# Gated cross-attention block: second norm by halves, a third buffer for x plus bias, the last low probabilities ahead of o

## The edit

The second norm's statistics, reciprocal deviation, normalisation and transposes are ordered half by half; `xb` has three buffers, and GpSimd makes it ahead of the second norm's deviation; VectorE makes the last low probabilities (pair 7) ahead of the reciprocals and o of the first eight heads.

```diff
-        xb = sb("xb", [P, 2, T, D])
+        xb = sb("xb", [P, 3, T, D])
 # GpSimd
-            def second_norm_scale(b):
-                pool.wait_ge(mv2_done, 2 * b + 2)
-                pool.tensor_tensor(ve2[:], mv2[:, :, 1], ln_eps[:], ALU.add).then_inc(ve2_done, 1)
-                pool.wait_ge(ve2_done, b + 1)
-                pool.tensor_tensor(rstd2[:], ve2[:], minus_half[:], ALU.pow).then_inc(rstd2_done, 1)
+            def second_norm_scale(b, t):
+                pool.wait_ge(mv2_done, 2 * b + t + 1)
+                pool.tensor_tensor(ve2[:, t:t + 1], mv2[:, t, 1:2], ln_eps[:, t:t + 1], ALU.add).then_inc(ve2_done, 1)
+                pool.wait_ge(ve2_done, 2 * b + t + 1)
+                at_least(pool, xn2_done, 2 * (b - 1) + t + 1)
+                pool.tensor_tensor(rstd2[:, t:t + 1], ve2[:, t:t + 1], minus_half[:, t:t + 1], ALU.pow).then_inc(rstd2_done, 1)
 
             def x_with_bias(b, u):
-                at_least(pool, x1_done, 2 * (b - 1))
-                pool.tensor_tensor(xb[:, u], x_sb[:, u], b2g_rows[:].unsqueeze(1).to_broadcast([P, T, D]),
+                at_least(pool, x1_done, 2 * (b - 2))
+                pool.tensor_tensor(xb[:, b % 3], x_sb[:, u], b2g_rows[:].unsqueeze(1).to_broadcast([P, T, D]),
                                    ALU.add).then_inc(xb_done, 1)
...
                 if has(s, 1) and s > 0:
                     first_norm_scale(n)
-                if has(s, -1):
-                    second_norm_scale(m)
                 if has(s, 1):
                     x_with_bias(n, nu)
+                if has(s, -1):
+                    second_norm_scale(m, 0)
+                    second_norm_scale(m, 1)
 # TensorE
             def second_norm_transposes(b):
-                pe.wait_ge(xn2_done, 2 * b + 2)
                 at_least(pe, qsa_done, rows_to(b + 2))
-                for k in range(KC):
-                    for t in range(T):
+                for t in range(T):
+                    pe.wait_ge(xn2_done, 2 * b + t + 1)
+                    for k in range(KC):
                         mm = pe.transpose(G_X2[:, k * N + t * P:k * N + (t + 1) * P], xn2[:, t, k * P:(k + 1) * P], ident32[:])
 # VectorE
-                                         in1=xb[:, u, t, :], op0=ALU.mult, op1=ALU.add).then_inc(x1_done, 1)
+                                         in1=xb[:, b % 3, t, :], op0=ALU.mult, op1=ALU.add).then_inc(x1_done, 1)
...
-            def second_norm(b, u):
-                dve.wait_ge(rstd2_done, b + 1)
-                for t in range(T):
-                    dve.tensor_scalar(xn2[:, t, :], x1[:, u, t, :], mv2[:, t, 0:1], rstd2[:, t:t + 1],
-                                      ALU.subtract, ALU.mult).then_inc(xn2_done, 1)
+            def second_norm(b, u, t):
+                dve.wait_ge(rstd2_done, 2 * b + t + 1)
+                dve.tensor_scalar(xn2[:, t, :], x1[:, u, t, :], mv2[:, t, 0:1], rstd2[:, t:t + 1],
+                                  ALU.subtract, ALU.mult).then_inc(xn2_done, 1)
...
                 if mid:
+                    p_low(m, 7)
                     reciprocals(m, 0)
-                if mid:
                     normalise(m, 0, 0)
-                if mid:
                     normalise(m, 0, 1)
-                if mid:
-                    p_low(m, 7)
                 if mid:
                     reciprocals(m, 1)
...
                     second_norm_stats(m, mu, 0)
+                    second_norm_sums(m, 0)
                     add_mlp(m, mu, 1)
                     second_norm_stats(m, mu, 1)
-                    second_norm_sums(m)
-                if mid:
-                    second_norm(m, mu)
+                    second_norm_sums(m, 1)
+                if mid:
+                    second_norm(m, mu, 0)
+                    second_norm(m, mu, 1)
```

More of the change, by code:

```diff
@@ L1243, in second_norm_stats, with second_norm_sums @@
                 dve.bn_stats(stats2[:, t, :], x1[:, u, t, :]).then_inc(stats2_done, 1)
-            def second_norm_sums(b):
-                for t in range(T):
-                    dve.wait_ge(stats2_done, 2 * b + t + 1)
-                    apart(dve)
-                    dve.bn_aggr(mv2[:, t, :], stats2[:, t, :]).then_inc(mv2_done, 1)
-            def second_norm(b, u):
-                dve.wait_ge(rstd2_done, b + 1)
-                for t in range(T):
-                    dve.tensor_scalar(xn2[:, t, :], x1[:, u, t, :], mv2[:, t, 0:1], rstd2[:, t:t + 1],
-                                      ALU.subtract, ALU.mult).then_inc(xn2_done, 1)
+            def second_norm_sums(b, t):
+                dve.wait_ge(stats2_done, 2 * b + t + 1)
+                apart(dve)
+                dve.bn_aggr(mv2[:, t, :], stats2[:, t, :]).then_inc(mv2_done, 1)
+            def second_norm(b, u, t):
+                dve.wait_ge(rstd2_done, 2 * b + t + 1)
+                dve.tensor_scalar(xn2[:, t, :], x1[:, u, t, :], mv2[:, t, 0:1], rstd2[:, t:t + 1],
+                                  ALU.subtract, ALU.mult).then_inc(xn2_done, 1)
             def x2T_low(b, u):
```

## The computation

```python
def reference(x, ctx, ...):
    x = x + tanh(g_xattn) * xattn(layernorm(x), ctx)
    x = x + tanh(g_ffn) * ffn(layernorm(x))          # layernorm here: "second norm"

def xattn(x, y):
    q = x @ Wq + bq; k = y @ Wk + bk; v = y @ Wv + bv      # 16 heads of 16
    attn = softmax(q k^T / 4)
    out = attn @ v
    return relu(out @ W1 + b1) @ W2 + b2

def ffn(x):                                          # 8 experts, top 2
    p = softmax(max(x @ gate_W + gate_b, 1e-4))
    w = max(p, 0.1) / (sum of the two largest); 0 outside the top 2
    return sum_e w_e * (x @ expert_W[e] + expert_b[e]) / 2
```

## The kernel as it stood

| what | before |
|---|---|
| time, median of 3 runs | 1044.95 us (1044.51 to 1046.32) |
| the profiled execution: time, span | 1045.09 us, 1043.4 us |
| mean granted clock of TensorE | 0.973 |
| TensorE (PE) busy | 952.3 us, 91% |
| VectorE (DVE) busy | 859.8 us, 82% |
| ScalarE (ACT) busy | 718.2 us, 69% |
| GpSimd (POOL) busy | 624.8 us, 60% |
| chain that ended last | PE 64%, DVE 19%, issue 12%, POOL 3% |

### Profiler output for the unedited kernel

The page is one execution under the profiler, slowest core; times in us unless marked ns, Lnnn a source line. Parts: engine busy times, 40 slices in busy tenths (PEclk is TensorE's granted clock), DMA queues, the critical chain, the costliest instruction groups (busy, mean ns, idle before and its releaser), DMA issues.

```text
span 1043.4 us, 26063 instructions
## 1 busy us (share of the span) xinstructions
PE 952.3 (91%) x9410; PEld 691.7 (66%) x9410; DVE 859.8 (82%) x2134; ACT 718.2 (69%) x1517; POOL 624.8 (60%) x792
## 2 busy tenths in 40 slices
PE   2669999999999999999999999999999999999997
PEld 2456667667666766766676776667677667767763
DVE  4676888888888888888888888888888888888875
ACT  4556677767767776776777677777767777776661
POOL 4525655566765556675556667555666755566643
PEclk9667999999999999999999999999999999999999
DMA  6000000000000000000000000000000000000000
GB/s 200 14 11 4 14 24 24 24 22 14 24 15 24 24 24 21 15 25 14 24 24 24 21 14 24 14 24 24 24 21 15 24 14 25 24 12 12 11 12 21
DMA packets 17471, 24.61 MB, mean 24 GB/s; under 512 B 2798, under 2 KB 8896, under 8 KB 17344
## 3 DMA queue, kind: packets, MB, share of 16 engines
q1 hardware_dynamic: 17344, 22.94, 6.9%
HBM read 14.54 MB, written 8.39 MB: 22 GB/s over the span
## 4 chain that ended last, share of the span: by engine, by line
PE 64%; DVE 19%; issue 12%; POOL 3%; ACT 1%; DMA 1%; SPq 0%; POOLq 0%; DVEq 0%; ACTq 0%
PE g L709 19%; PE e L709 16%; PE t L892 9%; DVE p_lo L1137 4%; PE t L758 4%; PE s L843 3%; DVE acc L1154 3%; POOL rstd L359 2%; PE g L919 2%; PE s L778 2%; DVE comb L1307 2%; DVE x L1238 1%; DVE xn L1254 1%; DVE o L1188 1%; PE g L718 1%
## 5 line engine op out<-in xcount | busy, mean ns | idle before, releaser
L371 POOL TENSOR_TENSOR p_lo<-p_f,p_hi 77x512 f16<-77x512 f32 x160 | 182.9, 1158 | 223.6 <-ACT p_hi L543 223.6
L709 PE MATMUL e<-we_hi,x2T_lo 128*128 128x512 f16 x496 | 189.7, 382 | 0.0
L709 PE MATMUL e<-we_hi,x2T_hi 128*128 128x512 f16 x496 | 188.9, 381 | 0.0
L709 PE MATMUL e<-we_lo,x2T_hi 128*128 128x512 f16 x496 | 188.9, 381 | 0.0
L542 ACT ACTIVATE p_f<-t 77x512 f32<-77x512 f32 x256 | 152.2, 594 | 27.0 <-PE t L758 26.5
L543 ACT ACTIVATE p_hi<-t 77x512 f16<-77x512 f32 x256 | 152.2, 595 | 0.0
L1154 DVE SCALAR_TENSOR_TENSOR acc<-e,comb,acc 128x256 f32<-128x256 f32 x307 | 145.5, 474 | 3.0 <-PE e L709 0.7
L778 PE MATMUL s<-v_hi,p_lo 77*128 77x17 f16 x1024 | 101.1, 173 | 30.5 <-DVE p_lo L1137 24.8
L778 PEld LDWEIGHTS s<-v_hi,p_lo 77*128 77x128 f16 x1024 | 83.9, 96 | 60.4 <-DVE p_lo L1137 27.7
L1199 DVE TENSOR_REDUCE row_max<-s 128x6 f32<-128x462 f32 (+1 forms) x192 | 107.8, 576 | 10.4 <-PE s L843 10.3
L780 PE MATMUL s<-v_hi,p_hi 77*128 77x17 f16 x1024 | 99.2, 170 | 0.0
(11 more groups left out here) (189 smaller groups left out, 2994.7 us busy)
## 6 DMA issues: line engine op xcount, KB each, us to landing
x_sb<-in_x SPq DMA_DIRECT2D x32, 256.0 KB, 2.6
out<-acc SPq DMA_DIRECT2D x32, 256.0 KB, 2.0
we_f<-in_L_ffn_expert_W SPq DMA_DIRECT2D x2, 1024.0 KB, 8.3
y_sb<-in_ctx SPq DMA_DIRECT2D x32, 57.8 KB
w_f<-in_L_xattn_W SPq DMA_DIRECT2D x2, 512.0 KB
wq_f<-in_L_xattn_Wq SPq DMA_DIRECT2D x1, 256.0 KB
wkv_f<-in_L_xattn_Wk SPq DMA_DIRECT2D x1, 192.0 KB
wkv_f<-in_L_xattn_Wv SPq DMA_DIRECT2D x1, 192.0 KB
```

The costliest lines, as they stand in the source:

```text
L371: pool.tensor_tensor(p_lo[:, r].rearrange("m h n -> m (h n)"), p_f[:, r, :], p_hi[:, r].rearrange("m h n -> m (h n)"), ALU.subtract).then_ ...
L709: mm = pe.matmul(out_ap, a, c, start=(i == 0), stop=(i == n - 1))
```

## Timing with the edit

Change in run time: -3.1%.

| what | before | after |
|---|---|---|
| time, median | 1044.85 us | 1013.38 us (1012.68 to 1013.95) |
| ratio, 95% interval | | 0.9688 (0.9676 to 0.9701) |
| span of the profiled execution | 1043.4 us | 1011.0 us |

What follows compares the result with a forecast made beforehand. TensorE, busy 91% of the span, sets the pace. 1.1 us by 31 rows is 34 us, plus some 4 at the ends, less 2 for new waits: 36 us saved, so 1009 us (996 to 1028 in eight of ten cases).

Steps and rivals of the forecast that it cites:

- The second norm, forecast at 0.5 us a row: TensorE's wait for xn2, about 0.62 us in each row, goes away; counted as 0.5 us because the qsT copy follows.
- three savings: On the chain before xn2: one `bn_aggr` (0.2 us), the collision with xb (0.8 us) and one xn2 operation (0.4 us).
- The copy of the query stack (`qsT`) as the next limit: Once xn2 is early, ScalarE's copy of qsT, ending at 536.87, releases the next transposes; hence 0.5 us counted.
- The last low probabilities, forecast at 0.6 us a row: TensorE's 0.72 us wait for the last p_lo: about 0.75 us of reciprocal and o leaves its path; 0.6 us counted.
- the discount: 0.6 us counted of the 0.72 us p_lo wait, because the first scores for the maximum need o, now later.
- The ends, forecast at 4 us: Some 4 us gained at the ends of the kernel, where the long waits are, beyond the repeated rows.
- The 34 us for the rows: Gain of the second norm and the last p_lo together, 1.1 us a row by 31 rows.
- 2 us for new waits: Taken off the summed gain for waits the change might newly create, leaving 36 us.
- The strongest way to a slower time: xb falls on VectorE's h_lo, holding TensorE 1.27 us each row, 39 us in all, about 1048 us; slower had 0.05.

## Looking back

### Why the prediction was right

The kernel was forecast at 1009 us (996 to 1028) and took 1013.4 us. The main cause is that two waits of TensorE for VectorE, once in each row of the batch, went away independently: 24.8 us for the last low probabilities and 23.9 us for the normalised input of the experts fell to 0.7 and 3.6 us. With the low probabilities put first alone the kernel took 1030.6 us (15.7 us less than the kernel before beside it), with the second norm by halves alone 1029.0 us (16.8 us less), and with both but the bias sum (`xb`, x plus the gated bias) at its old place 1014.1 us (32.2 us less). The two gains add up (32.5 us), and they are the whole change.

*The second norm, forecast at 0.5 us a row.* Right in size: 16.8 us by 31 rows is 0.54 us. Its cause was spread over three savings, one of them the earlier bias sum. The runs are sharper: either the halves or the earlier bias sum removes this wait. With the low probabilities first in both, the wait was 4.8 us with the halves and the late bias sum, and 5.0 with the early bias sum and no halves. With the halves but the bias sum at its old place, the second half's normalisation still stood in the collision (1.35 us), and the time was the same as with everything (ratios 0.9686 and 0.9688); with the earlier bias sum but without the halves the kernel took 1017.2 us (ratio 0.9715, with an interval that overlaps that of 0.9688). The third buffer and the earlier bias sum, once the halves are there, bring nothing that was measured.

*The copy of the query stack (`qsT`) as the next limit.* Right: TensorE's wait for it rose from 1.3 to 7.8 us, 0.2 us a row in the steady state.

*The last low probabilities, forecast at 0.6 us a row.* The direction was right and the size near (15.7 us by 31 rows is 0.51 us), but the reason given for the discount was not: it was to be the later normalised o, and it was GpSimd's key block (`k_block`). Low probabilities that start first stretch that operation from 1.26 to 1.70 us, and the scores for the maximum wait 14.5 us for it (3.4 before); for o they waited 1.4 us in two rows. That the size came out near all the same is luck. The trace of the kernel before had the sign of it: the two operations overlapped already (the key block from 518.36 to 519.61, the low probabilities from 518.83 to 520.16), and only the order of their starts turned. With this VectorE operation made for one of its two heads only, the key block took 1.43 us and the kernel 1007.7 us.

*The ends, forecast at 4 us.* This is the term that was mis-sized: they gave 0.4 us. The longest waits of the two lines did shrink, from 5.3 to 3.3 and from 2.5 to 0.6 us, but others grew: the longest for the low part of the transposed o from 1.7 to 4.0 us, for the low part of h from 0.9 to 2.0. The first transposes of the second norm came 0.4 us earlier and the last stretch kept its 21.8 us. The 34 us for the rows less 2 us for new waits, 32 us, are what the steady state gave (32.0 us), but that they agree so closely is luck. The forecast had room for 9.4 us of new waits (0.12 us twice in each of 31 rows, and the 2 us), and TensorE's waits for the key block and for the copy of the query stack alone grew by 17.6 us (4.7 to 22.3). Against that TensorE's busy time fell by 7.2 us (952.3 to 945.1), which the forecast did not have; where that comes from no run shows.

*The strongest way to a slower time: the earlier bias sum falls on the low part of h (`h_lo`).* In the change it happened in one early row (1.45 us) and then missed by about 0.2 us in each later row, and the threat was real. No step of the forecast says why the bias sum should clear it, so that it did is luck. With the low probabilities back behind o, everything else as changed, it happened in nearly every row: the low part of h took 1.45 us instead of 0.43, TensorE waited 29.0 us for it (0.96 us a row, where the forecast priced this at 1.27), and the kernel took 1059.4 us, 13.1 us slower than before. The order of the low probabilities pays twice in this kernel: 15.7 us by itself, and by keeping the bias sum clear of the low part of h.

### What to carry to other kernels

When two engines collide inside their instructions, moving one of them moves the collision; look in the trace for what will lie under it at the new place, and at the margin in time, before trusting the move. Where one of several savings on a chain already brings it under what the waiting engine needs, the others buy little or nothing and may cost: here the halves alone did it, and the early bias sum was harmless only thanks to another part of the change. When an operation is made to start first, price what it will delay on the other engine.

### What the runs showed of the hardware

The long instructions of VectorE beside GpSimd are one instruction standing still until the other engine's ends. The normalisation began 0.08 us after the bias sum and the pair of them lasted 1.67 us, where 0.73 us is their time without it; the low part of h beside the bias sum ended at 537.65, 0.28 us after the bias sum's end at 537.37; the low probabilities beside the key block took 1.33 us for 0.69 alone. The sum over experts on VectorE, which reads PSUM, keeps its time throughout, beside GpSimd too: over 307 executions in the kernel before the median was 0.473 us and the longest 0.486. It goes by who starts first, and the two engines take turns. In the changed kernel the low probabilities start at 503.51, while GpSimd's own last low probabilities run until 503.77, and end 0.55 us after that; the key block starts at 503.73 and ends 1.11 us after the low probabilities, 1.70 us in all instead of 1.26. In the kernel before the low probabilities ended 0.55 us after the key block that had started ahead of them. With one head only they ended at 503.04, and the key block 1.12 us later.

The Trainium skill says so in "SBUF — State Buffer", section "Who interferes with whom": VectorE with two inputs in SBUF contends with a GpSimd instruction that reads SBUF, and the order of issue decides which of them blocks. The numbers of the two low parts here agree, in both orders. The normalisation has only one tensor among its inputs, and the cast of the maxima one input. For these the same section has a second case, `cast` and `tensor_scalar` in a mode in which VectorE uses both pairs of ports; they did stand still here (1.35 us for 0.41, 0.64 us for 0.25), but no run shows which mode they were in.

GpSimd's power of one column of 128 values took 0.55 us, that of two columns 0.70 us: halving the columns saved 0.15 us. GpSimd's busy time rose by 27.0 us (624.8 to 651.8); the key block adds 13.4 us (81.7 to 95.1) and the second set of small operations of the second norm 21.7 us (28.4 to 50.1), and a small operation behind the key block (`comb_hi`), which no longer waits for VectorE's low probabilities, gives 13.3 us back (20.1 to 6.8).
